# Another order of VectorE's steps in three MLP turns, GpSimd's subtractions in pieces of 512 columns, and the last down products behind the queries

## What was changed

In turn 0 VectorE makes the last y (`y_a(BATCH - 1, 1)`) behind the first two low parts instead of ahead of them, and `wce_last` lies 2 KB further on in memory. In turn 7 the low part of T3 goes from ahead of `low(u, 0, 0)` to the end of the turn, and that of T2 into turn 8, behind `gate_1`. In turn 15 the first two tiles' normalisation and the statistics of the next batch (`first_rows`) come behind `sum_down(14, 1)` instead of behind `sum_down(14, 6)`. Behind the last turn TensorE makes the queries ahead of the last two down products, and VectorE reads and sums in that order, with `masks(0)` and `h_c(1, *)` last. GpSimd's subtractions are issued in pieces of 512 columns.

```diff
--- before.py
+++ after.py
@@ -281,7 +281,7 @@
         den = at("den", [P, 2 * SEQ], F32)
         wce_at = place[0]
         raw_j0 = at("raw_j0", [P, 4, 2 * P], F32)
-        wce_last = at("wce_last", [P, 2 * SEQ], F32, off=wce_at)
+        wce_last = at("wce_last", [P, 2 * SEQ], F32, off=wce_at + 4 * D)
         ya_at = place[0]
         ya = at("ya", [P, 3, 2, HALF, CHUNK], F32R)
         yraw_at = place[0]
@@ -625,13 +625,18 @@
 
             own = Chain(pool, pool_self, 4)
 
+            def pieces(n):
+
+                return [slice(i, min(i + D, n)) for i in range(0, n, D)]
+
             def split_slot(p, name):
 
 
                 pool.wait_ge(raw_slot[name], 32)
                 own.link(nc.gpsimd.tensor_copy(wsplit[:, p, 0, :], wlow[:, p, 1, :]))
-                nc.gpsimd.tensor_tensor(out=wsplit[:, p, 1, :], in0=wlow[:, p, 1, :], in1=wsplit[:, p, 0, :],
-                                        op=ALU.subtract).then_inc(slot_w, 1)
+                for n in pieces(SLOT):
+                    ins = nc.gpsimd.tensor_tensor(out=wsplit[:, p, 1, n], in0=wlow[:, p, 1, n], in1=wsplit[:, p, 0, n], op=ALU.subtract)
+                ins.then_inc(slot_w, 1)
 
 
             NORM_OPS, RMS_OPS = 7, 5
@@ -760,8 +765,11 @@
 
                 pool.wait_ge(mlp["w_hi"], 4 * v + n)
                 to, raw = w_up[v % 2], w_up_raw[v % 2]
-                return nc.gpsimd.tensor_tensor(out=to[:, j, 1, ops, :, :].rearrange("p o k n -> p (o k n)"), in0=raw[:, j, 1, ops, :].rearrange("p o n -> p (o n)"),
-                                               in1=to[:, j, 0, ops, :, :].rearrange("p o k n -> p (o k n)"), op=ALU.subtract)
+                for o in range(ops.start, ops.stop, 2):
+                    two = slice(o, min(o + 2, ops.stop))
+                    ins = nc.gpsimd.tensor_tensor(out=to[:, j, 1, two, :, :].rearrange("p o k n -> p (o k n)"), in0=raw[:, j, 1, two, :].rearrange("p o n -> p (o n)"),
+                                                  in1=to[:, j, 0, two, :, :].rearrange("p o k n -> p (o k n)"), op=ALU.subtract)
+                return ins
 
             def split_up(v, between=None):
 
@@ -778,7 +786,9 @@
             def split_dn(v):
 
                 pool.wait_ge(mlp["dn_hi"], v + 1)
-                nc.gpsimd.tensor_tensor(out=w_dn[v % 2][:, 1, :, :], in0=w_dn_raw[v % 2][:, 1, :, :], in1=w_dn[v % 2][:, 0, :, :], op=ALU.subtract).then_inc(mlp["w_dn"], 1)
+                for j in range(JB):
+                    ins = nc.gpsimd.tensor_tensor(out=w_dn[v % 2][:, 1, j, :], in0=w_dn_raw[v % 2][:, 1, j, :], in1=w_dn[v % 2][:, 0, j, :], op=ALU.subtract)
+                ins.then_inc(mlp["w_dn"], 1)
 
             def second_sums():
 
@@ -1201,11 +1211,13 @@
             pe.wait_ge(c["ctx_s"], 1)
             keys(ps[:, 0, :])
             values(ps[:, 1, :])
-            for t in range(PIECES):
+            for t in range(PIECES - 2):
                 down(TURNS - 1, t)
             pe.wait_ge(c["hT"], TPB)
             for half in range(2):
                 queries(half, ps[:, 2 + half, :])
+            for t in range(PIECES - 2, PIECES):
+                down(TURNS - 1, t)
 
             def turned_unit(b, u):
                 k, n = turn_of_unit(b, u)
@@ -2100,9 +2112,9 @@
             hidden_1(0, 0)
             up_1(0, 1)
             hidden_1(0, 1)
-            y_a(BATCH - 1, 1)
             low(0, 0, 0)
             low(0, 1, 0)
+            y_a(BATCH - 1, 1)
             hidden_2(0, 0)
             hidden_2(0, 1)
             low(0, 0, 1)
@@ -2110,6 +2122,8 @@
             for u in range(1, TURNS):
                 gate_1(u, 0)
                 gate_1(u, 1)
+                if u == MLP_GROUPS:
+                    second_lo(3)
                 sum_down(u - 1, 0)
                 if u + 1 == MLP_GROUPS:
                     second_lo(0)
@@ -2119,6 +2133,8 @@
                     second_lo(5)
                     second_lo(6)
                 sum_down(u - 1, 1)
+                if u + 1 == TURNS:
+                    first_rows()
                 sum_down(u - 1, 2)
                 sum_down(u - 1, 3)
                 up_2(u, 0)
@@ -2129,34 +2145,31 @@
                 hidden_1(u, 0)
                 hidden_1(u, 1)
                 sum_down(u - 1, 5)
-                if u + 1 == MLP_GROUPS:
-                    second_lo(2)
                 low(u, 0, 0)
                 low(u, 1, 0)
                 sum_down(u - 1, 6)
-                if u + 1 == TURNS:
-                    first_rows()
                 hidden_2(u, 0)
                 hidden_2(u, 1)
                 sum_down(u - 1, 7)
-                if u + 1 == MLP_GROUPS:
-                    second_lo(3)
                 low(u, 0, 1)
                 low(u, 1, 1)
+                if u + 1 == MLP_GROUPS:
+                    second_lo(2)
                 if u + 2 == TURNS:
                     first_norm()
             zeros_and_ones()
             keys_read(0, ps[:, 0, :], c["first"])
             values_read(0, ps[:, 1, :], c["first"])
             sum_down(TURNS - 1, 0)
-            sum_down(TURNS - 1, 1)
+            for t in range(1, PIECES - 2):
+                sum_down(TURNS - 1, t)
+            for half in range(2):
+                queries_read(0, half, ps[:, 2 + half, :], c["first"])
+            for t in range(PIECES - 2, PIECES):
+                sum_down(TURNS - 1, t)
+            masks(0)
             h_c(1, 0)
             h_c(1, 1)
-            for t in range(2, PIECES):
-                sum_down(TURNS - 1, t)
-            masks(0)
-            for half in range(2):
-                queries_read(0, half, ps[:, 2 + half, :], c["first"])
             dve.wait_ge(mlp["acc"], PIECES * TURNS)
 
             def heads_read(b, n):
```

## The program it belongs to

```python
def attn(x, w_qkv, w_swiglu, w_out):          # x is layernorm(x) here
    q, k, v = split(rms(x) @ w_qkv.T)
    q, k = rms(q), rms(k)
    w = exp(k)
    y = sigmoid(q) * (cumsum(w * v, axis=1) / (cumsum(w, axis=1) + 1e-6))
    u, g = split(y @ w_swiglu.T)               # 2 x 2048 columns
    return x + u * silu(g) @ w_out.T

x = x + attn(layernorm(x), ...)
x = x + xattn(layernorm(x), ctx, ctx, mask, ...)   # 32 heads, 8 key/value groups, causal
x = x + ffn(layernorm(x), ...)                     # 8 experts, top 2, and a shared one
```

## Baseline

| | |
|---|---|
| median of 3 runs | 1369.22 us |
| the profiled execution | 1369.84 us, span 1368.1 us |
| TensorE matmuls (PE) | 1299.4 us busy, 95% of the span |
| VectorE (DVE) | 879.9 us, 64% |
| ScalarE (ACT) | 725.2 us, 53% |
| GpSimd (POOL) | 729.1 us, 53% |
| GpSimd, L763 (weights' low parts) | 60 instructions, 125.6 us |
| granted TensorE clock, mean | 0.988 |

### Profiler output for the unedited kernel

One profiled execution on the slowest core, in us unless ns is written; L12 is line 12 of the kernel. 1 busy time (PEld: TensorE's weight loads), 2 busy tenths in 40 slices (PEclk: granted clock), 3 DMA queues, 4 the chain that ended last, 5 costly groups with the idle time before them and its releaser, 6 DMA issues.

```text
span 1368.1 us, 23707 instructions
## 1 busy us (share of the span) xinstructions
PE 1299.4 (95%) x7988; PEld 1034.1 (76%) x7988; DVE 879.9 (64%) x2182; ACT 725.2 (53%) x1305; POOL 729.1 (53%) x636
## 2 busy tenths in 40 slices
PE   8999997999998999999989999999989999999994
PEld 6887876888886888888867777777766977666772
DVE  5888755444555644444577878787776586666661
ACT  4454444443444544443317777777776324777772
POOL 4567675455548455455447655446553113656662
PEclk9999999999999999999999999999999999999997
DMA  6000001111122021111220000000011914555563
GB/s 231 1 1 1 16 32 62 46 47 46 47 68 71 23 70 47 47 47 46 93 93 3 20 21 21 21 21 2 6 48 63 397 50 162 98 103 105 98 102 45
DMA packets 30152, 86.21 MB, mean 63 GB/s; under 512 B 2960, under 2 KB 7824, under 8 KB 28624
## 3 DMA queue, kind: packets, MB, share of 16 engines
q1 hardware_dynamic: 19856, 59.51, 12.1%
q0 software_dynamic: 10176, 25.17, 9.3%
HBM read 65.54 MB, written 19.14 MB: 62 GB/s over the span
## 4 chain that ended last, share of the span: by engine, by line
PE 77%; DVE 7%; ACT 5%; POOL 5%; issue 4%; DMA 1%; POOLq 0%; DVEq 0%; ACTq 0%
PE ps L964 12%; PE ps L966 11%; PE ps L965 11%; PE ps L1081 7%; PE ps L1083 7%; PE ps L1082 7%; PE ps L1237 5%; PE ps L1418 5%; PE ps L1229 2%; DVE den L1902 2%; ACT sc L1732 2%; PE ps L1329 2%; PE ps L1261 2%; PE ps L1255 1%; ACT pt L1720 1%
## 5 line engine op out<-in xcount | busy, mean ns | idle before, releaser
L763 POOL TENSOR_TENSOR w_up<-w_up_raw,w_up 128x768 fp32r<-128x768 f32 (+1 forms) x60 | 125.6, 2129 | 96.6 <-ACT w_up L1563 96.6
L2076 DVE TENSOR_TENSOR acc<-ps,acc 128x512 f32<-128x512 f32 x128 | 87.9, 688 | 128.3 <-PE ps L966 127.6
L2206 DVE CUSTOM_DVE_ANT_0 sc<-ps,msk 128x256 f32<-128x256 f32 (+1 forms) x512 | 146.2, 353 | 28.0 <-PE ps L1229 15.3
L1720 ACT COPY pt<-ps 128x512 f32<-128x512 f32 x192 | 111.5, 581 | 77.5 <-PE ps L1237 77.5
L938 POOL DMA_INDIRECT out<-yx,ids x39 | 79.3, 2034 | 76.8 <-DMA out<-yx,ids 41.0
L1237 PEld LDWEIGHTS ps<-ident,sc 128*128 128x128 f32 x768 | 83.5, 140 | 45.0 <-issue 24.0
L1732 ACT ACTIVATE sc<-sc,mxs 128x256 f32<-128x256 f32 x256 | 116.8, 509 | 1.3 <-DVE mxs L2206 0.9
L856 POOL TENSOR_TENSOR sc<-mxs,sc 128x512 f32<-128x512 f32 x64 | 64.6, 1040 | 93.3 <-DVE mxs L2206 93.3
L1237 PE MATMUL ps<-ident,sc 128*128 128x128 f32 x768 | 109.7, 279 | 3.6 <-ACT pt L1720 3.6
L964 PE MATMUL ps<-w_dn,m_s 128*128 128x512 f32 x256 | 99.8, 390 | 2.6 <-DVE acc L2076 2.6
L1081 PE MATMUL ps<-yt,w_up 128*128 128x512 f32 x256 | 99.9, 390 | 2.1 <-ACT ups__93 L1613 1.4
(11 more groups left out here) (332 smaller groups left out, 3666.1 us busy)
## 6 DMA issues: line engine op xcount, KB each, us to landing
rawx<-weights SPq DMA_DIRECT2D x8, 1536.0 KB, 13.0
w_up_raw<-weights SPq DMA_DIRECT2D x15, 768.0 KB, 4.4
w_dn_raw<-weights SPq DMA_DIRECT2D x16, 512.0 KB, 5.3
wlow<-weights SPq DMA_DIRECT2D x3, 1536.0 KB, 6.7
ctx_raw<-ctx_t SPq DMA_DIRECT2D x8, 512.0 KB, 4.7
h_rows<-hd POOLq DMA_DIRECT2D x16, 256.0 KB, 4.3
out<-acc SPq DMA_DIRECT2D x4, 1024.0 KB, 4.6
w_up_raw<-weights SPq DMA_DIRECT2D x15, 256.0 KB, 4.7
```

The lines of the kernel that those rows point to most:

```text
L763: return nc.gpsimd.tensor_tensor(out=to[:, j, 1, ops, :, :].rearrange("p o k n -> p (o k n)"), in0=raw[:, j, 1, ops, :].rearrange("p o n - ...
L1720: nc.scalar.copy(pt[:, u % PLACES, :], bank).then_inc(turned[k], 1)
L2076: nc.vector.tensor_tensor(acc[:, tile, :], ps[:, BANK_D[t % 2], :], acc[:, tile, :], ALU.add).then_inc(mlp["acc"], 1)
L2206: ins = nc.vector.tensor_tensor_reduce(sc[:, at_, n * w:(n + 1) * w], ps[:, u % 4, n * w:(n + 1) * w], m_in, -0.25, 3e38, ALU.add, ALU.min ...
```

## Forecast, written ahead of the run

The prediction took TensorE, busy for 95% of the span, to bound the kernel, with gains only where it stands still. It summed 8 + 1.5 + 3.5 = 13 us, 1369.2 to 1356.5 us, range 1351 to 1363.

## Measured

The edit hardly moved the run time (-0.46%).

| | before | after |
|---|---|---|
| median, in one comparison | 1370.8 us (1367.05 to 1376.95, 10 runs) | 1364.48 us (1360.16 to 1369.59, 10 runs) |
| ratio | | 0.9954, 95% interval 0.9938 to 0.9971 |
| the profiled execution | 1369.84 us, span 1368.1 | 1360.16 us, span 1358.4 |

The kernel is faster, by 0.46%, half of the 13 us that were forecast. The profiled execution of the changed kernel is its fastest of ten, so its trace shows more gain (9.7 us) than the medians (6.3 us).

The account below looks back on a forecast made before the run.

Parts of the forecast that it names:

- Ninth turn, the low parts of the hidden features ahead of T3's: Start of the ninth turn: with the low parts first, all is ready before TensorE is; 8 us saved.
- First turn, the last y behind two low parts: End of the first turn: product 1 starts near 222.1 instead of 226.8, product 2 waits till about 228.8; 1.5 us saved.
- Last turn, h made early: Last turn: keys, waiting for GpSimd's split, start 0.5 us earlier, first maxima about 3 us earlier; together 3.5 us saved.
- Some 0.5 us later: Last turn: GpSimd's split, which ended at 688.6, ends some 0.5 us later in six pieces, an estimate.
- no cost for the pieces of the turns: All turns: the 13 us sum has no term for them; only the slower case counts five more GpSimd instructions a turn, 0.5 us.
- The strongest way to the other side: Ninth turn's later products stall, y stalls the second turn, weights come late in all 15 turns: 1373 us; slower given 0.02.

## Afterwards

### Why the forecast got the direction and missed the size

The forecast was 13 us less, 1356.5; measured were 6.3 us less, 1364.48, just above the range's end at 1363. The main cause of the gain: in the turn before the ninth, VectorE no longer stands for 6.04 us at the low part of T3, an operand that is first needed at product 7, the third of the ninth turn, ahead of the steps that release TensorE. That one move alone gave 8.6 us (1362.41 against 1371.04). The main cause of the miss: GpSimd's pieces, which were counted as off the path, take back more than half of what the three new orders give. With the orders and every subtraction whole the kernel took 1356.74 us against 1371.81 (0.9889), 15.1 us less; with the pieces the ratio is 0.9954, in another comparison, so they cost 0.65%, some 9 us. In the old orders the same pieces cost 2.0 us (1373.09 against 1371.04).

- **Ninth turn, the low parts of the hidden features ahead of T3's, 8 us saved: right.** Alone it saved 8.6 us; the turns became 7.1 us shorter in its trace. The 6.4 us wait of TensorE and the half clock behind it are gone; a wait of 0.7 us for a down sum is new in the changed kernel's trace.
- **First turn, the last y behind two low parts, 1.5 us saved: about right.** That product 2 would wait for its low part till 228.8 came true (229.08 in the trace). Alone the move gave 2.0 us, with an interval from 0.1 to 2.9. In the traces it gives nothing or one microsecond, as the half clock now falls on product 2 and holds for 3 to 6 us, which the forecast did not name.
- **Last turn, h made early, the queries ahead of the last two down products and h_c(1), the normalisation of the next batch's h, behind the down sums, 3.5 us saved: right.** Alone it gave 3.7 us (1367.37 against 1371.04). The keys wait for GpSimd's split, as forecast, and h_c(1) behind the sums takes 1.00 us.
- **"Some 0.5 us later" for the split of 3072 columns in six pieces, and no cost for the pieces of the turns: this is the step that failed.** The split took 0.7 us more, but with it alone in pieces the kernel took 1360.15 us against 1356.74 without pieces, 3.4 us more, of which the trace shows 0.6. With every turn's subtractions in pieces and the split whole it took 1361.68, 4.9 us more.
- The strongest way to the other side had the ninth turn's operands stall its later products by as much as before, and the weights come late in all 15 turns. A stall of that kind came, of 3 us and in some traces only, at a lost turn at the memory; no wait for late weights shows in the changed kernel's trace.

Where the turns' pieces cost is shown in part. With the subtractions of the eighth turn alone in pieces the kernel took 1361.55 us, 4.8 more than without pieces. GpSimd then comes some 0.7 us later to the sums of the ninth turn's operands, and VectorE waits half a microsecond for one of them (T4's), which it finds ready where the eighth turn is whole. The low part of T3, an instruction that reads both operands from SBUF and whose neighbours of the same shape took 1.21 us, then took 7.04 us in both traces that have the eighth turn in pieces and the split whole; with the eighth turn whole and the new order it took 3.2 to 3.3 us in four of four. TensorE waited 3 us for it at product 7 of the ninth turn, and the turns took 468.9 us in both instead of 464.5 to 465.8. The new order makes this low part shortly before its use: at 3.3 us nothing waits for it, at 7.0 TensorE does.

But this isn't the only place, or not surely. With the fourteen other turns in pieces and the eighth and the split whole the median was 1361.73, 5.0 us above the kernel without pieces, though its trace shows no loss in the turns (464.6 us). The parts, 3.4, 4.8 and 5.0, don't add up to 9. The kernel without pieces rests on four runs, and its interval (0.9873 to 0.9905) overlaps that of the fourteen turns in pieces (0.9895 to 0.9935). So it is shown that the pieces cost the miss, and that a lost turn at the memory is one way; how much of the 9 us goes that way stays open, as do the other 2.8 us of the split's pieces.

The changed kernel's own profiled execution is one in which the low part of T3 took 3.33 us although the eighth turn was in pieces. It is its fastest of ten runs. Whether the slower ones lost this turn isn't shown, as no trace of them was taken.

The Trainium skill, page "SBUF — State Buffer", section "SBUF: two separate sides", says that a VectorE operation with two SBUF inputs and a GpSimd operation that reads SBUF exclude each other, and that whichever starts first keeps the shared ports for its whole instruction. The traces agree with the exclusion: VectorE's 1.21 us became 3.26 beside one subtraction of 2.42. They go further: an instruction that waited was passed over by three more of GpSimd's, and took 7.05 us.

### What to carry to other kernels

In an engine that runs in order, look for a step that waits for something its neighbours don't need, and put it behind those that release the bottleneck: here one such move alone gave 8.6 us, more than the 6.3 us of the whole change. Before splitting an instruction of another engine to let it breathe, ask which engine's finishing time is awaited: here the split's own end was, and an early gap for VectorE was worth nothing. When an operand is moved close to its use, count the longest time that its making may take beside the engine it shares memory with, not its time alone, and time each part of a mixed change by itself.

### What the runs showed of the hardware that was not expected

- Two engines' turns at the memory are not a matter of one instruction: VectorE instructions of one form (128 x 1024, both inputs in SBUF) took 1.21 us where GpSimd did not hold them up, 3.2 to 3.3 us behind one GpSimd instruction, and 7.04 and 7.05 us when they lost to four in a row. The start doesn't decide it by itself: begun 0.14 to 0.18 us behind GpSimd's instruction, the same step took 3.3 us in five traces and 7.0 in two. What decides stays open.
- Behind waits of TensorE of the same length the granted clock fell in one execution and not in another. After 2.97 us for h it stayed at 1.00 in the kernel before (693 to 720 us); after 2.92 us for the split it was 0.84 on average over those 27 us in the kernel with pieces alone.
- Runs of one kernel differ by up to 10 us (1367.05 to 1376.95 for the kernel before, 1360.16 to 1369.59 for the changed one), and stages that the change doesn't touch differ from trace to trace, too: the part behind the last maximum, mainly the routed experts, took 332.2 to 336.4 us. One trace shows where time can go, not where the median's time goes.
